# The window mask of a local attention: written into the score banks by ScalarE, in place of a mask matmul

**Trace summary.** How to read it: one execution, slowest core, us unless ns; L and a number is a source line. 1 busy time by engine, 2 the same in 40 slices (tenths; PEclk the granted TensorE clock), 3 DMA queues, 4 the chain that set the end, 5 groups by cost and what they waited for, 6 DMA issues and landing times. The chain is left out here.

```text
span 2112.8 us, 80561 instructions
## 1 busy us (share of the span) xinstructions
PE 1855.3 (88%) x32778; PEld 1370.7 (65%) x32778; DVE 1675.9 (79%) x3371; ACT 1198.2 (57%) x2229; POOL 1304.7 (62%) x2356
## 2 busy tenths in 40 slices
PE   2346778658999999999999989999899999999995
PEld 1213545436777777777777767777677776777773
DVE  4356656557989898889889898888988888898873
ACT  1302554435766666675666666666666666666652
POOL 0000000078878788787877878787777878778750
PEclk9756888769999999999999999999999999999997
DMA  1000000023222233222332223322223222232220
GB/s 31 11 0 23 16 15 7 0 75 100 71 63 65 64 81 84 62 69 61 79 90 60 68 61 77 94 65 58 70 70 95 69 61 68 61 79 63 62 50 21
DMA packets 121210, 122.70 MB, mean 58 GB/s; under 512 B 54342, under 2 KB 70932, under 8 KB 120852
## 3 DMA queue, kind: packets, MB, share of 16 engines
q1 hardware_dynamic: 120852, 117.67, 22.5%
HBM read 22.14 MB, written 1.05 MB: 11 GB/s over the span
## 5 line engine op out<-in xcount | busy, mean ns | idle before, releaser
L378 POOL TENSOR_TENSOR rotated<-times_cos,times_sin 128x512 f32<-128x512 f32 x384 | 489.3, 1280 | 53.2 <-DVE times_sin L828 53.0
L386 POOL TENSOR_TENSOR rotated<-rotated,inv_norm 128x512 f32<-128x512 f32 x384 | 395.1, 1045 | 7.5
L825 DVE TENSOR_TENSOR times_cos<-bank,rotary_tables 128x512 f32<-128x512 f32 x384 | 261.4, 681 | 132.9 <-ACT squares L459 87.8
L605 PE MATMUL bank<-w_hi,xs_hi 128*128 128x512 f32 x576 | 287.7, 499 | 38.1 <-DVE times_sin L828 17.6
L459 ACT ACTIVATE squares<-bank 128x512 f32<-128x512 f32 x384 | 229.5, 598 | 147.7 <-PE bank L607 142.9
L828 DVE TENSOR_TENSOR times_sin<-bank,rotary_tables 128x512 f32<-128x512 f32 x384 | 261.2, 680 | 0.0
L830 DVE TENSOR_REDUCE sum_squares<-squares 128x8 f32<-128x512 f32 x384 | 259.6, 676 | 0.0
L344 POOL MEMSET three_halves<- 128x32 f32 x1 | 0.1, 124 | 418.9 <-POOLq L1289 418.9
L614 PE MATMUL bank<-ident,rotated 128*128 128x128 f32 x1536 | 243.9, 282 | 5.5 <-ACT qT L477 0.8
L477 ACT ACTIVATE qT<-bank 128x512 f32<-128x512 f32 x192 | 114.9, 598 | 226.5 <-PE bank L614 226.5
L606 PE MATMUL bank<-w_lo,xs_hi 128*128 128x512 f32 x576 | 231.1, 401 | 0.0
(11 more groups left out here) (235 smaller groups left out, 3782.2 us busy)
## 6 DMA issues: line engine op xcount, KB each, us to landing
v_windows<-v_tokens SPq DMA_DIRECT2D x1440, 64.0 KB, 2.0
w_stage<-in_Wqkv_dram SPq DMA_DIRECT2D x36, 256.0 KB, 3.6
w_o<-in_Wo_dram SPq DMA_DIRECT2D x6, 512.0 KB, 4.0
ctx_tok<-in_ctx_dram SPq DMA_DIRECT2D x8, 256.0 KB, 2.7
w<-in_W_dram SPq DMA_DIRECT2D x6, 341.0 KB
x_tok<-in_x_dram SPq DMA_DIRECT2D x8, 128.0 KB, 2.5
mask_rows<-in_mask_dram SPq DMA_DIRECT2D x8, 128.0 KB, 2.9
out_dram<-y_tok SPq DMA_DIRECT2D x8, 128.0 KB, 1.8
```

The source lines that it names most:

```text
L378: nc.gpsimd.tensor_tensor(U[:, f // 4, f % 4, :], tc[:, f % 2, :], ts[:, f % 2, :], ALU.add).then_inc(added.sem, 1)
L386: nc.gpsimd.tensor_tensor(v, v, r, ALU.mult).then_inc(scaled.sem, 1)
L605: nc.tensor.matmul(out, xh[u % 2][:, tok], wh[:, c, :], start=True, stop=False)
L825: nc.vector.tensor_tensor(tc[:, f % 2, :].rearrange("p (h d) -> p h d", d=DH), Dk[k % 2][:, :].rearrange("p (h d) -> p h d", d=DH), cos, A ...
```

**Starting point.**

| | before |
|---|---|
| time, median of 3 (lowest to highest) | 2117.83 us (2116.39 to 2118.41) |
| time of the profiled execution | 2114.57 us |
| its span | 2112.8 us |
| TensorE busy | 1855.3 us (88%) |
| VectorE busy | 1675.9 us (79%) |
| GpSimd busy | 1304.7 us (62%) |
| ScalarE busy | 1198.2 us (57%) |

**Reference program.**

```python
def attn_layer(x, Wqkv, qs, ksc, Wo):          # 16 heads of 64, windows of 32 tokens
    q, k, v = heads(x @ Wqkv)
    q, k = rotary(l2norm(q) * qs), rotary(l2norm(k) * ksc)
    # each window of 32 queries sees its own 32 keys and the 32 before
    sim = einsum('bhwie,bhwje->bhwij', q, look(k)) * 8.0
    sim = where((it < jb) | (it > jb + 32) | (jb == -1), -max, sim)
    out = einsum('bhwij,bhwje->bhwie', softmax(sim), look(v))
    return out @ Wo
for i in range(6):
    x = attn_layer(shift_tokens(x), ...) + x
    x = ffn_layer(shift_tokens(x), ...) + x
```

**Change tried.** ScalarE writes the mask into the two score banks by an activation `Copy` that broadcasts the bf16 mask over the eight head pairs, and the score matmuls (all `start=False`, as before) add onto it. The two mask matmuls are left only for the very first tile. The write of bank a for a tile waits for the subtraction that frees this bank (the tile before). In ScalarE's order, the writes for tile 1 stand before `keep_qk(a, q, 5)`, and those for tile 0 of a unit before `keep_qk(i, p, 1)` of the same unit, one turn of the pipeline ahead of its scores. TensorE waits for both writes through a new counter.

```diff
+    mask_set = cnt("mask_in_bank", 4)
...
+            def set_mask(u, t):
+                for a in range(2):
+                    act.wait_ge(shifted.sem, shifted.at(u, 2 * t - 1 + a))
+                    nc.scalar.activation(A[a][:, :].rearrange("p (g d) -> p g d", d=DH),
+                                         maskb[:, t, :].unsqueeze(1).broadcast_to([P, G, DH]), ACT.Copy).then_inc(mask_set.sem, 1)
...
                 if s4:
                     gelu(c, 2)
                 if s2:
+                    set_mask(a, 1)
                     keep_qk(a, q, 5)
...
                     keep_v(i, 10)
+                    if i:
+                        set_mask(i, 0)
                     keep_qk(i, p, 1)
                     keep_v(i, 11)
...
             def scores(u, p, t, half):
                 if half == 0:
                     pe.wait_ge(kept.sem, kept.at(u, 4 * (t + 1)))
-                    pe.wait_ge(shifted.sem, shifted.at(u, 2 * t))
-                    for a in range(2):
-                        nc.tensor.matmul(A[a][:, :], identb[:, :], maskb[:, t, :].unsqueeze(1).broadcast_to([P, G, DH]),
-                                         start=True, stop=False, skip_group_check=True)
+                    if u == 0 and t == 0:
+                        for a in range(2):
+                            nc.tensor.matmul(A[a][:, :], identb[:, :], maskb[:, t, :].unsqueeze(1).broadcast_to([P, G, DH]),
+                                             start=True, stop=False, skip_group_check=True)
+                    else:
+                        pe.wait_ge(mask_set.sem, mask_set.at(u, 2 * t))
```

**Effect.** New time over old: 1.0113, so slower.

The kernel with the change takes 2142.56 us (median of 4 runs, 2138.9 to 2146.43), the kernel before 2118.12 us (4 runs, 2116.39 to 2122.36): 24.4 us more, a ratio of 1.0113 with a 95% interval of 1.0089 to 1.0137. The interval lies above 1: the kernel is slower, by 1.1%.

The account below looks back on a forecast made before the run. The prediction took TensorE as the bound, busy 32.58 of 32.81 us per unit. Net losses of about 0.5 us (tile 1) and 0.1 us (tile 0), times 48, gave 24 to 29 us; slightly reduced: 2140 us, range 2090 to 2168.

Parts of the forecast that it names:

- The stall at tile 1: Writes before the qT copy, which the transposes follow without slack: 1.0 us of writes delays them by 1.0 us.
- The 0.54 us that come back at tile 1: TensorE time saved where tile 1's mask matmul pair is gone, leaving about +0.5 us net per unit.
- Tile 0: a stall of 0.6 us against 0.54 us saved: Next unit's tile 0: writes after the subtractions delay the copy its transposes need; net about +0.1 us per unit.
- The sum: Both tiles' net losses, 0.5 to 0.6 us per unit, times 48 units: 24 to 29 us slower.
- The little that was taken off for waits elsewhere: Unsized reduction of the summed loss, since TensorE's waits elsewhere may absorb some of it.
- The other side: Stalls shrink as VectorE finishes earlier relative to TensorE; half of 51 us kept, about 2092 us; chance of faster 0.24.

**Why the prediction was right, and where its parts were not.**

The forecast was 2140 us, slower, in a range of 2090 to 2168; measured were 2142.56 us against 2118.12, slower by 24.4 us. A unit is one layer of one batch, 48 in all; its mean is the time from the first to the last output projection over 47.

The main cause: ScalarE's two mask writes (0.60 us each, 1.10 to 1.20 us a pair) stand in its fixed order just before a copy of q that TensorE's next transposes need. TensorE waited for that copy for 70.6 us in 92 waits, where the kernel before waited 0.8 us once. The second cause is that TensorE gets little back: with the mask taken out altogether, at no cost to any engine, the kernel took 2108.8 us against 2115.2, and its mean unit was unchanged at 33.3 us. Together: the waits for the q copy and for the operand of the hidden layer grew by 90 us, another wait shrank by 5 us, and 51 us of mask matmuls went; what is left, 33 us, is near the 29 us by which the profiled span grew.

- *The stall at tile 1, 1.0 us per unit.* Right, though the rows that the prediction named show only one copy of 0.60 us and not the 1.0 us of two in a row; two writes in a row took 1.10 us. The transposes had been free to start 0.15 us after the copy ended, so there was nothing to hide it: the trace after shows 1.03 us. With the writes kept and the mask matmuls put back on top, the stretch up to the scores of tile 1 grew by 0.96 us.
- *The 0.54 us that come back at tile 1, so net +0.5 us per unit.* Right for the stretch (+0.42 us), too large for the unit. With only tile 1 written by ScalarE the kernel was 10.8 us slower, some 0.24 us per unit by the mean of all units. The prediction took the added delay of one stretch as the delay of the unit. But VectorE is busy for 29.4 of 32.8 us, and a TensorE that comes later waits less for it at the next meeting, a part of the difference: before the layer norm's transposes 13.3 us in all, against 17.6 us before.
- *Tile 0: a stall of 0.6 us against 0.54 us saved, net +0.1 us.* This step failed, and it is the one to learn from. The stall was there, somewhat smaller (0.44 us in the unit read, 0.55 us per stall with tile 0 alone). But the 0.54 us was not saved. Some 3.6 us after the scores of tile 0 start, TensorE meets the end of a chain, from its projection through ScalarE's square, copies, table load and gelu and VectorE's gate, to the second pair of hidden-layer matmuls. That chain starts from a projection ahead of the mask matmuls, so taking them out does not start it sooner. In the kernel before it ended just as TensorE arrived (4.1 us of waiting in all); after the change TensorE waited there in every unit, 0.50 us in the mean and 23.8 us in all. With only tile 0 written by ScalarE the kernel was 16.5 us slower, 0.41 us per unit and not 0.1.
- *The sum.* 0.5 and 0.1 us were forecast per unit; the two tiles alone measured 0.24 and 0.41 us, and both together 0.59 us. The sums nearly agree (0.6, 0.65 and 0.59 us), by two errors that offset each other. The little that was taken off for waits elsewhere came on no row. The forecast time was right partly by luck.
- *The other side, that half of the 51 us would be kept.* The run with no mask shows that it could not be, with the other instructions in their present order. Some 6.5 us were had, and in its trace they lie ahead of the first output projection, 6.0 of them before any mask matmul runs, so that even these may not be the mask's.

That the writes themselves are slow, or slow down the scores, is not borne out. A score matmul takes 224 ns in the mean before and after, and a write takes a median of 601 ns where a copy of the same shape takes 597 ns. The Trainium skill, "ScalarE: Activation LUTs", section "What ACT_TABLE_LOAD costs", gives 186 ns plus 0.833 ns per element for an activation with immediate operands, and an overlap of about 93 ns for two in a row. By that page an estimate for these 512 elements is 613 ns for one and 1.13 us for two; the trace is close, with 601 ns for one and 1.10 us for two.

The place of the writes matters, and the trace of before has to be read for the copy behind them and the time that it has to spare. At the first place that copy was ready 0.78 us before tile 0's transposes needed it. With tile 0 alone written by ScalarE, and its writes moved behind three more copies, they stalled no transposes, but TensorE waited 0.77 us for the copy that the hidden layer needs, which before had been ready only 0.15 us early, and the kernel took 2156.2 us, 24 us more than with the first place (2131.8 us). Put where ScalarE stood idle for 0.87 us per unit, they did not lengthen the 31 of 47 units that had no pause (32.9 us in the median, 33.1 us before). TensorE there waited 15.6 us in 43 units for the writes themselves, and 16 us less before the hidden layer than with the first place (6.6 against 22.3 us). But that kernel also had 26.0 us of pauses inside TensorE's rows of matmuls for which no releaser shows, and took 2141.1 us, so that it does not settle what a good place would be worth.

**What to carry to other kernels.**

Before work is moved off an engine that is busy 99% of the time, look for the next places where it meets another engine with no slack: where the other engine's part does not depend on the saved work, what is saved between two such meetings comes back as a wait at the second. Ask for the receiving engine not how busy it is, but which of its instructions stands right behind the new work, who needs it, and how long after its end. And the cheapest test of such a move is the kernel with the work left out: here it would have told, before anything was moved, that 51 us of matmuls were worth some 6.5 us at most.

**What the hardware showed that was not expected.**

With the same instructions on every engine, and only the place of two of ScalarE's changed within its list (tile 0's writes, from before the second qk copy to behind the exp), TensorE's rows of small matmuls were cut by pauses of 0.9 to 2.9 us in the middle, 16 times and 26.0 us in all. With the earlier place there were three, of 4.0 us in all, and in the kernel before one of 1.6 us. The semaphores explain none of it; the profile calls it issue.

The traces show two things more. The pauses come at fixed places in TensorE's list: half of them 3268 to 3270 matmuls (five units) behind another one, and the three with the earlier place stand at the same matmuls as three of the sixteen. And the profile's DMA table has a queue of kind "instruction", which moved 255 packets of 16 KB; here it is in the window from 1083 to 1087 us, around the pause of 2.41 us:

```profile
q8 instruction: 1, 0.02, 1.5%
```

Each of the sixteen pauses ends 1.2 to 1.5 us after a packet of this queue has ended, and so do the three with the earlier place and the one of the kernel before; of times taken evenly over the layers only some 5% lie so. So TensorE most likely stood still until its next instructions had arrived. Why they came late so often in this kernel, when the same list ran through with fewer pauses at the earlier place, the traces do not show, and no run tested it.
